# Graph attention on one core: scores as whole fp32 matmuls of 64 rows, with nothing split for them

## The chip, the cores and the metric

The kernel runs on one core of a Trainium2 chip. A core has TensorE (PE in the profile; its weight loads are shown apart as PEld), VectorE (DVE), ScalarE (ACT), GpSimd (POOL) and SyncE (SP), which here only starts DMA transfers. The metric is the device time of one execution in microseconds (us). TensorE writes its results to PSUM; VectorE and ScalarE can read them there.

## What is computed

Eight batches of 1024 nodes with 64 features, one matrix adj of 1024 x 1024 for all of them, everything in fp32:

```python
Q = jnp.einsum('bnc,oc->bno', x, Wq) + bq
K = jnp.einsum('bnc,oc->bno', x, Wk) + bk
V = jnp.einsum('bnc,oc->bno', x, Wv)
score = jnp.einsum('bnc,bmc->bnm', Q, K)
score = jax.nn.softmax(score, axis=1)
score = jnp.einsum('bnm,mc->bnc', score, adj)
out = jnp.einsum('bnm,bmc->bnc', score, V)
x = _layernorm(x + out, axis=-1)
```

The softmax runs over the query nodes (axis 1), so each key node has its own maximum and sum. By associativity the kernel forms adj times x once for all batches, scales its rows by the reciprocal of the sums, multiplies the exponentials with that, and applies Wv last.

## The kernel before

A batch has eight chunks of 128 key nodes. For each chunk, PE makes scores of 128 keys by 1024 queries (two PSUM banks of 512), VectorE takes the negative maximum of each key's row (`maxima`, line 549), and ScalarE the exponential with its sum (`exps`, line 456). Two score buffers exist, so a chunk waits for the exponential of the chunk two before it. Two chunks make a step (`u`), four steps a batch.

The score matmul runs in fp32r, a faster form of fp32 that keeps fewer bits. To keep the accuracy, operands are split in a rounded part (high) and the rest (low), and low parts are put on rows of the array that would stand empty, since a product over 64 features needs only 64 of the 128 rows. `k_split` holds the low part of k in rows 0 to 63 and the high part in rows 64 to 127; q_high and q_low are doubled over both row halves by a DMA (`double_q`). So a chunk is four fp32r matmuls over all 128 rows: two query halves, each with q_high and q_low (lines 289 and 291). The projection (`project`, lines 273 and 275) works the same way with x split over the rows and the weights split in w_high and w_low.

The rounding is on ScalarE (`round_x`, `round_q`, `round_k`), the rest on VectorE (`split_q`, `split_k`, `split_x`), in the loop the split of x on GpSimd (line 693). Every engine has its own program, written by hand, and runs it in order; semaphores join them.

In the head, two batches of scores (eight steps) are interleaved with the eight groups of adj times x (`adj_times_x`, lines 309 to 311: 24 fp32r matmuls a group, over the whole array). After that comes the looped part, a software pipeline: while batch b is aggregated (`aggregate`, line 328), batch b+2 is scored and b+3 projected. `aggregate` uses whole fp32 matmuls that fill 64 columns of the array; chunks of even and odd number go to the two column halves. Per step PE does an aggregation of two chunks, then the scores of two chunks; at the end of a batch come eight small matmuls with Wv (`mix`, line 341). Six batches are scored here; the last two are only aggregated.

Of the kernel before, what the change touches and what calls it, by code (L numbers as in the profile page):

```python
# [6 lines left out]
F32R = mybir.dt.float32r  # L7
# [34 lines left out]
def gnn_resnorm_kernel(nc: bass.Bass, xT, xn, adjT, w_all, out):  # L42
# [14 lines left out]
    with ctx:  # L57
# [10 lines left out]
        weights = sb("weights", [P, P + C + 1])  # L68
        w_raw = weights[:, 0:P]
        wv = weights[:, P:P + C]  # L70
        bias = weights[:, P + C:P + C + 1]
        w_high = sb("w_high", [P, P], F32R)
        w_low = sb("w_low", [P, P], F32R)

        x_raw = sb("x_raw", [P, N])
        x_split = sb("x_split", [P, N], F32R)

        q_high = sb("q_high", [P, 2, N], F32R)
        q_low = sb("q_low", [P, 2, N], F32R)
        k_split = sb("k_split", [P, 2, N], F32R)  # L80
# [51 lines left out]
        x_landed = sem("x_landed")  # L132
        xn_landed = [sem(f"xn_landed{i}") for i in range(4)]
        adj_landed = [sem(f"adj_landed{i}") for i in range(RAW_ADJ)]
        q_doubled = [sem(f"q_doubled{i}") for i in range(2)]
# [8 lines left out]
        w_rounded = sem("w_rounded")  # L144
        x_rounded = sem("x_rounded")
        xn_rounded = sem("xn_rounded")
        adj_rounded = sem("adj_rounded")
        q_rounded = sem("q_rounded")
        k_rounded = sem("k_rounded")
# [3 lines left out]
        w_split = sem("w_split")  # L153
# [4 lines left out]
        q_split = sem("q_split")  # L158
        k_split_done = sem("k_split_done")
# [10 lines left out]
        x_split_done = sem("x_split_done")  # L170
# [9 lines left out]
        FROM_ONE = (k_split_done, residual_added, agg_copied, scores_ready, mixed, centered,  # L180
# [13 lines left out]

        def half_k(h):
            return slice(h * HALF_K, (h + 1) * HALF_K)
# [5 lines left out]
        def _(sp):  # L202
            def load_x(batch):
                for half in range(2):
                    sp.dma_start(x_raw[half * C:(half + 1) * C, :], xT[batch]).then_inc(x_landed, 16)
# [15 lines left out]
            load_x(0)  # L221
# [15 lines left out]
            sp.wait_ge(x_split_done, 3)  # L237
            load_x(3)
            load_adj(6)
            load_adj(7)  # L240
            double_q(2, 0)
# [5 lines left out]
            with sp.Fori(0, LOOPED // 2) as i:  # L247
                for par in range(2):
                    b = i * 2 + par
                    sp.wait_ge(x_split_done, b + HEAD + 2)  # L250
                    load_x(b + HEAD + 2)
                    double_q(b + HEAD + 1, 1 - par)
                    store(b)
            for b in range(LOOPED, LAST):
                if b + HEAD + 1 < B:
                    double_q(b + HEAD + 1, 1 - b % 2)
                store(b)
# [8 lines left out]
        def _(pe):  # L266
            def project(batch):

                pe.wait_ge(x_split_done, batch + 1)
                pe.wait_ge(k_split_done, after(batch * HALVES))  # L270
                for h in range(HALVES):
                    cols = slice(h * BANK, (h + 1) * BANK)
                    nc.tensor.matmul(misc[:, cols], w_high[:, :], x_split[:, cols],  # L273
                                     start=True, stop=False)
                    nc.tensor.matmul(misc[:, cols], w_low[:, :], x_split[:, cols],  # L275
                                     start=False, stop=True).then_inc(projected, 1)

            def score(batch, par, u):

                if u == 0:  # L280
                    pe.wait_ge(q_doubled[par], (batch - par) * 16 + 32)
                    pe.wait_ge(k_split_done, after(batch * HALVES + HALVES))
# [12 lines left out]
            def adj_times_x(group, ks=range(NCH)):  # L295
# [7 lines left out]
                rows = acc[:, (u % Y_BANKS) * BANK:(u % Y_BANKS + 1) * BANK]  # L303
                a, b = adj_high[:, u % ADJ_BUFS, :], adj_low[:, u % ADJ_BUFS, :]
                for k in ks:
# [3 lines left out]
                    nc.tensor.matmul(rows, a[:, ms], xn_high[:, k, :], start=(k == 0), stop=False)  # L309
                    nc.tensor.matmul(rows, a[:, ms], xn_low[:, k, :], start=False, stop=False)  # L310
                    last = nc.tensor.matmul(rows, b[:, ms], xn_high[:, k, :], start=False,  # L311
# [38 lines left out]
            pe.wait_ge(w_split, 1)  # L350
            project(0)
            adj_times_x(0)
            for b in range(HEAD):
                for u in range(STEPS):
# [13 lines left out]
                    if u == 0:  # L368
                        project(b + 1)
# [3 lines left out]
            def batch(b, par, scoring, projecting):  # L373
                for u in range(STEPS):
                    aggregate(b, par, u, acc)
                    if projecting and u == 0:
                        pe.wait_ge(residual_added, after(b))
                        project(b + HEAD + 1)
                    if scoring:
                        score(b + HEAD, par, u)  # L380
                if projecting:
                    pe.wait_ge(k_split_done, after((b + HEAD + 2) * HALVES))
# [28 lines left out]
        def _(act):  # L411
            act.dma_start(weights[:, :], w_all).then_inc(w_landed, 16)

            def round_x(batch):
                act.wait_ge(x_landed, batch * 32 + 32)
                if not isinstance(batch, int) or batch > 0:
                    act.wait_ge(projected, batch * HALVES)
                nc.scalar.activation(x_split[:, :], x_raw[:, :], ACT.Copy).then_inc(x_rounded, 1)  # L418

            def round_q(batch, par):  # L420
                for h in range(HALVES):
                    cols = slice(h * BANK, (h + 1) * BANK)
                    act.wait_ge(projected, batch * HALVES + (h + 1))
                    if not isinstance(batch, int) or batch > 1:

                        act.wait_ge(scores_ready, after((batch - 1) * NCH))
                    nc.scalar.activation(q_high[0:C, par, cols], misc[0:C, cols], ACT.Identity,  # L427
                                         bias=bias[0:C, :]).then_inc(q_rounded, 1)

            def round_k(batch, par):  # L430
                for h in range(HALVES):
                    cols = slice(h * BANK, (h + 1) * BANK)
                    act.wait_ge(projected, batch * HALVES + (h + 1))
                    nc.scalar.activation(k_split[C:P, par, cols], misc[C:P, cols], ACT.Identity,
                                         bias=bias[C:P, :]).then_inc(k_rounded, 1)
# [350 lines left out]
```

## Time and profile before

| | us |
|---|---|
| runs shown: lowest, median, highest | 208.92, 210.08, 212.4 |
| profiled execution: span from first to last instruction | 208.4 |
| PE busy in that span | 197.3 |
| VectorE busy | 140.6 |
| ScalarE busy | 123.6 |
| GpSimd busy | 61.1 |

The span is that of a single profiled execution; the runs are device times without a profile, which also hold what lies around the span. Matmuls are pipelined: an instruction's own duration holds the way through the array, so the distance between two starts tells what one costs in a row of them.

### The profile page before, as it was taken

What the parts mean: (1) busy time and instruction counts of PE and PEld (TensorE: products, weight loads), DVE (VectorE), ACT (ScalarE), POOL (GpSimd) and SP (SyncE); (2) the same over time, 40 slices, a digit from 0 to 9 for tenths busy, and PEclk for the clock granted to TensorE, in tenths of its full rate; (3) what the DMA queues carried; (4) which work ended last, traced back from release to release, by engine and by line L of the source; (5) the groups of instructions that cost most, each with busy time, mean ns of one, the idle gap of its engine ahead of it and who ended that gap; (6) DMA issues with size and microseconds to landing.
All of it is one profiled execution on the core that took longest, in us unless ns stands there. A gap on an engine that the chain in (4) does not pass through costs nothing.

```text
span 208.4 us, 2711 instructions
## 1 busy us (share of the span) xinstructions
PE 197.3 (95%) x870; PEld 121.6 (58%) x870; DVE 140.6 (67%) x295; ACT 123.6 (59%) x193; POOL 61.1 (29%) x46
## 2 busy tenths in 40 slices
PE   7579999999999999999999999999999999999990
PEld 3158888888888855465456546544654653563540
DVE  1479174575258768967968796797889686483175
ACT  3586265763388457694966769496767736651030
POOL 0004404404404021026304901740480035007063
PEclk9958999999999999999999999999999999999996
DMA  6999616209140032200450091046006001000102
GB/s 161 341 328 207 189 42 186 78 0 254 50 94 11 0 101 50 50 3 0 153 99 0 15 213 24 0 125 127 0 3 151 0 3 50 0 3 7 44 2 101
DMA packets 5738, 17.00 MB, mean 82 GB/s; under 512 B 864, under 2 KB 1248, under 8 KB 5728
## 3 DMA queue, kind: packets, MB, share of 16 engines
q1 hardware_dynamic: 5584, 16.78, 29.5%
q10 hardware_dynamic: 144, 0.10, 0.2%
q8 instruction: 5, 0.08, 0.2%
q14 instruction: 5, 0.04, 0.1%
HBM read 10.58 MB, written 2.10 MB: 61 GB/s over the span
## 4 chain that ended last, share of the span: by engine, by line
PE 88%; DVE 4%; DMA 3%; issue 1%; SPq 1%; ACT 1%; POOL 1%; POOLq 0%; DVEq 0%
PE acc L328 25%; PE scores L289 16%; PE scores L291 14%; PE acc L309 7%; PE acc L311 7%; PE acc L310 7%; PE misc L341 7%; PE scores L328 3%; DMA x_nodes<-xn 3%; PE misc L273 2%; PE misc L275 2%; DVE neg_max L549 1%; DVE xn_low L584 1%; DVE x_split L578 1%; DVE stats L657 1%
## 5 line engine op out<-in xcount | busy, mean ns | idle before, releaser
L456 ACT ACTIVATE probs<-scores,neg_max 128x1024 f32<-128x1024 f32 x64 | 71.0, 1113 | 40.0 <-DVE neg_max L549 40.0
L549 DVE TENSOR_REDUCE neg_max<-scores 128x1 f32<-128x1024 f32 x64 | 75.4, 1220 | 24.6 <-PE scores L291 24.6
L328 PE MATMUL acc<-probs,ax_scaled 128*64 128x512 f32 x224 | 53.6, 603 | 0.3 <-POOL ax_scaled L702 0.3
L289 PE MATMUL scores<-q_high,k_split 128*128 128x512 f32 x128 | 52.8, 413 | 0.0
L291 PE MATMUL scores<-q_low,k_split 128*128 128x512 f32 x128 | 50.3, 393 | 0.0
L289 PEld LDWEIGHTS scores<-q_high,k_split 128*128 128x128 f32 x128 | 24.0, 187 | 22.7 <-ACT probs L456 17.6
L727 POOL TENSOR_TENSOR adj_low<-adj_raw,adj_high 128x1024 fp32r<-128x1024 f32 x7 | 16.8, 2395 | 47.1 <-ACT adj_high L445 47.1
L328 PEld LDWEIGHTS acc<-probs,ax_scaled 128*64 128x64 f32 x224 | 13.9, 136 | 25.2 <-issue 24.8
L309 PE MATMUL acc<-xn_high,adj_high 128*128 128x512 f32 x64 | 26.1, 408 | 2.5 <-DVE xn_low L584 2.5
L291 PEld LDWEIGHTS scores<-q_low,k_split 128*128 128x128 f32 x128 | 24.1, 188 | 3.8
L310 PE MATMUL acc<-xn_low,adj_high 128*128 128x512 f32 x64 | 25.9, 404 | 0.0
L311 PE MATMUL acc<-xn_high,adj_low 128*128 128x512 f32 x64 | 25.9, 404 | 0.0
L693 POOL TENSOR_TENSOR x_split<-x_raw,x_split 64x1024 fp32r<-64x1024 f32 x4 | 9.4, 2362 | 42.7 <-ACT x_split L418 42.7
L427 ACT ACTIVATE q_high<-misc,weights 64x512 fp32r<-64x512 f32 x16 | 10.0, 676 | 16.5 <-PE misc L275 16.5
L709 POOL TENSOR_TENSOR cent<-y,moments 128x512 f32<-128x512 f32 x7 | 7.3, 1049 | 40.6 <-DVE moments L570 34.5
L520 DVE COPY ax<-acc 128x512 f32<-128x512 f32 x8 | 5.5, 692 | 17.8 <-PE acc L311 17.7
L341 PEld LDWEIGHTS misc<-weights,agg 128*128 128x128 f32 x128 | 14.9, 191 | 3.0 <-issue 3.0
L309 PEld LDWEIGHTS acc<-xn_high,adj_high 128*128 128x128 f32 x64 | 12.7, 198 | 5.6 <-issue 2.9
L341 PE MATMUL misc<-weights,agg 128*128 128x64 f32 x128 | 15.7, 276 | 0.0
L310 PEld LDWEIGHTS acc<-xn_low,adj_high 128*128 128x128 f32 x64 | 12.7, 199 | 2.7
L311 PEld LDWEIGHTS acc<-xn_high,adj_low 128*128 128x128 f32 x64 | 12.6, 196 | 2.7
L456 ACT ACTIVATION_READ_ACCUMULATOR probs<-scores,neg_max 128x1 f32 x64 | 12.5, 196 | 0.0
(51 smaller groups left out, 167.7 us busy)
## 6 DMA issues: line engine op xcount, KB each, us to landing
x_raw<-xT SPq DMA_DIRECT2D x16, 256.0 KB, 4.1
adj_raw<-adjT SPq DMA_DIRECT2D x8, 512.0 KB, 4.5
x_nodes<-xn SPq DMA_DIRECT2D x4, 512.0 KB, 8.0
q_high<-q_high SPq DMA_DIRECT2D x8, 256.0 KB, 3.8
q_low<-q_low SPq DMA_DIRECT2D x8, 256.0 KB, 4.0
out<-normed SPq DMA_DIRECT2D x7, 256.0 KB, 2.0
out<-y SPq DMA_DIRECT2D x2, 128.0 KB, 1.7
weights<-w_all ACTq DMA_DIRECT2D x1, 96.5 KB, 2.9
```

Source lines behind the costliest of these rows:

```text
L289: nc.tensor.matmul(scores[s][:, cols], keys, q_high[:, par, cols], start=True, stop=False)
L291: last = nc.tensor.matmul(scores[s][:, cols], keys, q_low[:, par, cols], start=False, stop=True)
L309: nc.tensor.matmul(rows, a[:, ms], xn_high[:, k, :], start=(k == 0), stop=False)
L310: nc.tensor.matmul(rows, a[:, ms], xn_low[:, k, :], start=False, stop=False)
L311: last = nc.tensor.matmul(rows, b[:, ms], xn_high[:, k, :], start=False, stop=(k == NCH - 1))
L328: last = nc.tensor.matmul(into[s * C:(s + 1) * C, h * BANK:(h + 1) * BANK], ax_scaled[:, par, 2 * u + s, :], probs[:, par, 2 * u + s, h * ...
L341: last = nc.tensor.matmul(misc[:, k * P:k * P + C], agg[:, k * P:(k + 1) * P], wv, start=True, stop=True)
L427: nc.scalar.activation(q_high[0:C, par, cols], misc[0:C, cols], ACT.Identity, bias=bias[0:C, :]).then_inc(q_rounded, 1)
L456: nc.scalar.activation(probs[:, par, j, :], scores[s][:, :], ACT.Exp, bias=neg_max[:, par, j:j + 1], accum_out=sums[:, par, j:j + 1]).then ...
L549: nc.vector.tensor_reduce(neg_max[:, par, j:j + 1], scores[s][:, :], AX_X, ALU.max, negate=True).then_inc(max_done, 1)
L693: nc.gpsimd.tensor_tensor(x_split[C:P, :], x_raw[C:P, :], bits(x_split[C:P, :]), ALU.subtract).then_inc(x_split_done, 1)
L727: nc.gpsimd.tensor_tensor(adj_low[:, j % ADJ_BUFS, :], adj_raw[:, j % RAW_ADJ, :], bits(adj_high[:, j % ADJ_BUFS, :]), ALU.subtract).then_ ...
```

## The change

A score matmul now takes q and k in whole fp32 over 64 rows. The first 512 queries lie on rows 0 to 63, the others on rows 64 to 127, so the two query halves of a chunk use the two row halves of the array. For that the projection gives, from weights laid out twice, q on the upper and k on the lower rows for one half of the nodes and the other way round for the other half; ScalarE copies both with the bias (`copy_qk`, one instruction of 128 x 512 for each half), and a DMA copies each half of k to the other rows (`double_k`, `k_again`). The projection is in fp32 too, from x as it is loaded; x has two buffers. All splits of w, x, q and k go, with the instructions on ScalarE, VectorE and GpSimd that made them. adj and x_nodes stay split. The core of the diff:

```diff
-            def double_q(batch, par):
-                sp.wait_ge(q_rounded, batch * HALVES + HALVES)
-                sp.dma_start(bits(q_high[C:P, par, :]), bits(q_high[0:C, par, :])).then_inc(q_doubled[par], 16)
-                sp.wait_ge(q_split, batch * HALVES + HALVES)
-                sp.dma_start(bits(q_low[C:P, par, :]), bits(q_low[0:C, par, :])).then_inc(q_doubled[par], 16)
+            def double_k(batch, par):
+                sp.wait_ge(qk_copied, after(batch * HALVES + HALVES))
+                for h in range(HALVES):
+                    sp.dma_start(k_again[rows(h), par, :],
+                                 qk[rows(1 - h), par, h, :]).then_inc(k_doubled[par], 16)
...
             load_adj(1)
-            sp.wait_ge(x_split_done, 1)
-            load_x(1)
+            load_x(1, 1)
             load_adj(2)
-            double_q(0, 0)
+            double_k(0, 0)
             load_adj(3)
-            sp.wait_ge(x_split_done, 2)
-            load_x(2)
-            double_q(1, 1)
+            sp.wait_ge(projected, 1)
+            load_x(2, 0)
+            double_k(1, 1)
             load_adj(4)
...
-            def project(batch):
-                pe.wait_ge(x_split_done, batch + 1)
-                pe.wait_ge(k_split_done, after(batch * HALVES))
+            def project(batch, par):
+                pe.wait_ge(x_landed[par], (batch - par) * 8 + 16)
+                pe.wait_ge(qk_copied, after(batch * HALVES))
                 for h in range(HALVES):
-                    cols = slice(h * BANK, (h + 1) * BANK)
-                    nc.tensor.matmul(misc[:, cols], w_high[:, :], x_split[:, cols],
-                                     start=True, stop=False)
-                    nc.tensor.matmul(misc[:, cols], w_low[:, :], x_split[:, cols],
-                                     start=False, stop=True).then_inc(projected, 1)
+                    last = nc.tensor.matmul(misc[:, h * BANK:(h + 1) * BANK], w_qk[rows(h), :],
+                                            x_half[rows(h), par, :], start=True, stop=True)
+                last.then_inc(projected, 1)
...
                     for h in range(HALVES):
-                        cols = slice(h * BANK, (h + 1) * BANK)
-                        keys = k_split[:, par, j * P:(j + 1) * P]
-                        nc.tensor.matmul(scores[s][:, cols], keys, q_high[:, par, cols],
-                                         start=True, stop=False)
-                        last = nc.tensor.matmul(scores[s][:, cols], keys, q_low[:, par, cols],
-                                                start=False, stop=True)
+                        last = nc.tensor.matmul(scores[s][:, h * BANK:(h + 1) * BANK], keys(par, h, j),
+                                                qk[rows(h), par, h, :], start=True, stop=True)
                     last.then_inc(scores_ready, 1)
...
+            def copy_qk(batch, par, h):
+                act.wait_ge(projected, batch + 1)
+                if not isinstance(batch, int) or batch > 1:
+                    act.wait_ge(scores_ready, after((batch - 1) * NCH))
+                nc.scalar.activation(qk[:, par, h, :], misc[:, h * BANK:(h + 1) * BANK], ACT.Identity,
+                                     bias=bias[:, h:h + 1]).then_inc(qk_copied, 1)
...
             act.wait_ge(w_landed, 16)
-            nc.scalar.activation(w_high[:, :], w_raw, ACT.Copy).then_inc(w_rounded, 1)
-            round_x(0)
+            copy_qk(0, 0, 0)
+            copy_qk(0, 0, 1)
             round_adj(0)
-            round_xn(0)
-            round_xn(1)
-            round_xn(2)
-            round_q(0, 0)
-            round_xn(3)
+            for part in range(XN_PARTS):
+                round_xn(part)
             round_adj(1)
-            round_k(0, 0)
-            round_x(1)
```

Two places show how the instructions stand now. The first is the beginning of ScalarE's program, with the semaphores waited for in brackets. Before (L461 w_high is the rounding of the weights, L418 that of x, L445 that of adj, L440 that of x_nodes):

```order
L412 DMA weights<-w_all 128x193
L461 ACT_TABLE_LOAD
L461 ACTIVATE w_high<-weights 128x128 [waits w_landed]
L418 ACTIVATE x_split<-x_raw 128x1024 [waits x_landed]
L445 ACTIVATE adj_high<-adj_raw 128x1024 [waits ax_copied,adj_landed0]
L440 ACTIVATE xn_high<-x_nodes 128x1024 [waits xn_landed0]
```

And in the changed kernel (L413 is `copy_qk`, L424 rounds adj, L419 rounds x_nodes):

```order
L406 DMA weights<-w_all 128x194
L413 ACT_TABLE_LOAD [waits projected]
L413 ACTIVATE qk<-misc,weights 128x512 [waits w_landed]
L413 ACTIVATE qk<-misc,weights 128x512 [waits projected]
L424 ACTIVATE adj_high<-adj_raw 128x1024 [waits ax_copied,adj_landed0]
L419 ACTIVATE xn_high<-x_nodes 128x1024 [waits xn_landed0]
```

The table load and the two copies now come behind the wait for batch 0's projection, and the rounding of adj and x_nodes behind them; before, the first copies of q stood behind three parts of x_nodes.

The second place is PE in the head, the end of group 1 of adj times x, the first score step and the projection of batch 1. Before:

```order
L311 MATMUL acc<-xn_high,adj_low 128x512
L289 MATMUL scores0<-q_high,k_split 128x512
L291 MATMUL scores0<-q_low,k_split 128x512
L289 MATMUL scores0<-q_high,k_split 128x512
L291 MATMUL scores0<-q_low,k_split 128x512
L289 MATMUL scores1<-q_high,k_split 128x512
L291 MATMUL scores1<-q_low,k_split 128x512
```

And in the changed kernel (L305 ends the group, L285 is the score matmul, L265 the projection, L303 begins the next group):

```order
L305 MATMUL acc<-xn_high,adj_low 128x512
L285 MATMUL scores0<-qk,k_again 128x512
L285 MATMUL scores0<-qk 128x512
L285 MATMUL scores1<-qk,k_again 128x512
L285 MATMUL scores1<-qk 128x512
L265 MATMUL misc<-x_half,weights 128x512 x2
L303 MATMUL acc<-xn_high,adj_high 128x512
```

Eight matmuls of a step have become four, two for each chunk; where they stand between the groups is as before.

## Rows read from the trace of the kernel before

**Rows 1.** The page: busy us, share and instructions of each engine; shares of the chain.
```profile
PE 197.3 (95%) x870; PEld 121.6 (58%) x870; DVE 140.6 (67%) x295; ACT 123.6 (59%) x193; POOL 61.1 (29%) x46
...
PE 88%; DVE 4%; DMA 3%; issue 1%; SPq 1%; ACT 1%; POOL 1%; POOLq 0%; DVEq 0%
```
**Rows 2.** Stretches: length, then busy us and instructions of PE, PEld, DVE, ACT, POOL; clock.
```profile
12.00:75.00 63.00, 62.72 (x266) 51.39 (x268) 39.03 (x43) 35.30 (x52) 17.81 (x8) 0.96 0.42 114
75.00:185.00 110.00, 110.00 (x502) 59.56 (x504) 85.37 (x170) 78.33 (x129) 33.97 (x25) 1.00 0.22 53
```
**Rows 3.** Groups by line and shape: count, busy us, mean ns, idle before and releaser.
```profile
L328 PE MATMUL acc<-probs,ax_scaled 128*64 128x512 f32 x224 | 53.6, 603 | 0.3 <-POOL ax_scaled L702 0.3
...
L541 DVE SCALAR_TENSOR_TENSOR k_split<-misc,weights,k_split 64x512 fp32r<-64x512 f32 x16 | 11.4, 754 | 0.3
L533 DVE SCALAR_TENSOR_TENSOR q_low<-misc,weights,q_high 64x512 fp32r<-64x512 f32 x16 | 11.2, 735 | 0.1
```
**Rows 4.** Chain that ended last, looped part: start us, us, what (L289 and L291 alternate).
```profile
104.15 0.43 PE scores L289
104.58 0.23 PE scores L291
...
105.28 0.24 PE scores L289
...
106.21 1.87 PE acc L328 x8
...
110.16 1.78 PE misc L341 x16
...
113.81 0.43 PE misc L273
...
116.76 1.87 PE acc L328 x8
```
**Rows 5.** Timeline of PE in the head: start us, us, line, operation, tiles, count.
```profile
61.54 0.39 PE L289 MATMUL scores<-q_high,k_split 128*128 128x512 f32 x1
...
63.13 0.39 PE L291 MATMUL scores<-q_low,k_split 128*128 128x512 f32 x1
63.36 0.39 PE L309 MATMUL acc<-xn_high,adj_high 128*128 128x512 f32 x1
```
**Rows 6.** Timeline of the start; in brackets the idle time before and its releaser.
```profile
1.17 1.28 ACT L461 ACT_TABLE_LOAD   x1 [1.17 <-PEq L778]
...
1.47 5.49 PE L349 MATMUL acc<-zeros 128*128 128x512 f32 x6 [1.47 <-DVE zeros L523]
...
7.17 1.06 ACT L445 ACTIVATE adj_high<-adj_raw 128x1024 fp32r<-128x1024 f32 x1 [0.28 <-DMA adj_raw<-adjT]
...
8.26 1.23 DVE L592 TENSOR_TENSOR adj_low<-adj_raw,adj_high 128x1024 fp32r<-128x1024 f32 x1
...
9.48 1.06 ACT L440 ACTIVATE xn_high<-x_nodes 128x1024 fp32r<-128x1024 f32 x1 [1.26 <-DMA x_nodes<-xn]
...
10.57 2.47 DVE L584 TENSOR_TENSOR xn_low<-x_nodes,xn_high 128x1024 fp32r<-128x1024 f32 x2 [1.09 <-ACT xn_high L440]
...
11.94 0.76 PE L309 MATMUL acc<-xn_high,adj_high 128*128 128x512 f32 x1 [2.54 <-DVE xn_low L584]
```
**Rows 7.** Stretch behind the start; the column after POOL is the granted clock.
```profile
12.00:14.00 2.00, 2.00 (x5) 1.61 (x6) 1.94 (x2) 1.99 (x3) 0.00 (x0) 0.50 1.08 361
```
**Rows 8.** Timeline of ScalarE and VectorE in a step of the looped part.
```profile
101.06 1.25 ACT L434 ACTIVATE k_split<-misc,weights 64x512 fp32r<-64x512 f32 x2
101.33 2.36 DVE L549 TENSOR_REDUCE neg_max<-scores 128x1 f32<-128x1024 f32 x2 [0.25 <-PE scores L291]
...
104.73 0.19 ACT L456 ACTIVATION_READ_ACCUMULATOR probs<-scores,neg_max 128x1 f32 x1
```
**Rows 9.** The page's DMA issues: tiles, queue, count, KB each, median us to landing.
```profile
adj_raw<-adjT SPq DMA_DIRECT2D x8, 512.0 KB, 4.5
```

More of the change, by code:

```diff
@@ L131, in gnn_resnorm_kernel @@
         w_landed = sem("w_landed")
-        x_landed = sem("x_landed")
+        x_landed = [sem(f"x_landed{i}") for i in range(2)]
         xn_landed = [sem(f"xn_landed{i}") for i in range(4)]
         adj_landed = [sem(f"adj_landed{i}") for i in range(RAW_ADJ)]
-        q_doubled = [sem(f"q_doubled{i}") for i in range(2)]
+        k_doubled = [sem(f"k_doubled{i}") for i in range(2)]
         out_stored = sem("out_stored")
@@ L193, in ax_count, with rows @@
             return group + (1 + Y_BANKS)
+        def rows(h):
+            return slice(h * C, (h + 1) * C)
         def half_k(h):
@@ L202, in _, with load_x @@
         def _(sp):
-            def load_x(batch):
-                for half in range(2):
-                    sp.dma_start(x_raw[half * C:(half + 1) * C, :], xT[batch]).then_inc(x_landed, 16)
+            def load_x(batch, par):
+                sp.dma_start(x_half[:, par, :], xT[batch]).then_inc(x_landed[par], 16)
             def load_adj(j):
@@ L302, in adj_times_x @@
                 pe.wait_ge(ax_copied, group + 1)
-                rows = acc[:, (u % Y_BANKS) * BANK:(u % Y_BANKS + 1) * BANK]
+                into = acc[:, (u % Y_BANKS) * BANK:(u % Y_BANKS + 1) * BANK]
                 a, b = adj_high[:, u % ADJ_BUFS, :], adj_low[:, u % ADJ_BUFS, :]
@@ L308, in adj_times_x @@
                     ms = slice(k * P, (k + 1) * P)
-                    nc.tensor.matmul(rows, a[:, ms], xn_high[:, k, :], start=(k == 0), stop=False)
-                    nc.tensor.matmul(rows, a[:, ms], xn_low[:, k, :], start=False, stop=False)
-                    last = nc.tensor.matmul(rows, b[:, ms], xn_high[:, k, :], start=False,
+                    nc.tensor.matmul(into, a[:, ms], xn_high[:, k, :], start=(k == 0), stop=False)
+                    nc.tensor.matmul(into, a[:, ms], xn_low[:, k, :], start=False, stop=False)
+                    last = nc.tensor.matmul(into, b[:, ms], xn_high[:, k, :], start=False,
                                             stop=(k == NCH - 1))
@@ L381, in batch @@
                 if projecting:
-                    pe.wait_ge(k_split_done, after((b + HEAD + 2) * HALVES))
+                    pe.wait_ge(qk_copied, after((b + HEAD + 2) * HALVES))
                 else:
@@ L475, in _, with batch @@
                         round_adj(b * STEPS + u + 2)
-                    if u == 0:
-                        round_q(b + 1, (b + 1) % 2)
-                    if u == 1:
-                        round_k(b + 1, (b + 1) % 2)
-                    if u == 2:
-                        round_x(b + 2)
+                    if u < HALVES:
+                        copy_qk(b + 1, (b + 1) % 2, u)
                     exps(b, b, u)
-            def batch(b, par, scoring, projecting, splitting):
+            def batch(b, par, scoring, projecting):
                 for u in range(STEPS):
@@ L489, in batch @@
                         nc.scalar.activation(agg[:, :], acc[:, :], ACT.Copy).then_inc(agg_copied, 1)
-                    if projecting and u == 0:
-                        round_q(b + HEAD + 1, 1 - par)
-                    if projecting and u == 1:
-                        round_k(b + HEAD + 1, 1 - par)
-                    if splitting and u == 3:
-                        round_x(b + HEAD + 2)
+                    if projecting and u < HALVES:
+                        copy_qk(b + HEAD + 1, 1 - par, u)
                     if scoring:
@@ L730, in _, with batch @@
             divide_ax(0, 0)
-            def batch(b, par, splitting, following):
+            def batch(b, par, following):
                 if following:
@@ L743, in _ @@
                 for par in range(2):
-                    batch(i * 2 + par, par, True, True)
+                    batch(i * 2 + par, par, True)
             for b in range(LOOPED, LAST):
-                batch(b, b % 2, b + HEAD + 2 < B, b + 1 < LAST)
+                batch(b, b % 2, b + 1 < LAST)
             ks = half_k(0)
```

137 lines of the change are left out of this document (36 added, 101 removed).

## Prediction

> **What bounds the kernel now.** I read the page's busy shares first, then its chain that ended last, then single stretches. TensorE (PE) is busy 95% of the span and holds 88% of the chain [rows 1]; by stage, its busy time fills the head (12 to 75 us) and the looped part (75 to 185 us) to within 0.3 us [rows 2]. So what VectorE, ScalarE or GpSimd save is worth nothing until it shortens PE's own row of work or lets that row start earlier. Three places must be priced: the looped part, the head, and the start before 11.94 us.
>
> A step of the looped part is read in the chain [rows 4]. The aggregation (line 328) takes 1.87 us for four whole fp32 matmuls of 512 columns. The two chunks of scores that follow take 2.06 us (104.15 to 106.21): eight fp32r records, the first 0.43, the others some 0.23. The first is 0.20 longer because the array goes from column halves to the whole array. PE never stands still in between. In the head the same eight records take 1.82 us (61.54 to 63.36), since the products with adj around them also use the whole array and nothing changes mode [rows 5].
>
> **What the change removes and does not remove.** VectorE loses the q and k splits (11.2 and 11.4 us [rows 3]) and the x splits, ScalarE and GpSimd lose the rounding and splitting of x. All of it lay beside a busy PE, so I price it at nothing. Left is PE's row, the start, and what SyncE now loads in another order.
>
> **A score step.** Eight fp32r records become four fp32 matmuls, two for each half of the rows. The aggregation is the nearest row: also four fp32 matmuls of 512 columns, also in two halves of the array (of columns there). Its 224 records are two for each of 112 matmuls, with a mean of 603 ns; yet eight of them take only 1.87 us, so the two halves do run side by side [rows 3, 4]. If row halves do the same, a score step costs 1.87 us with its change of mode in it; the loads ahead of it have 128 columns instead of 64, so I take 1.90. The upper bound is 2.07 (another 0.20 for the change of mode).
>
> **The looped part.** Per batch: two plain steps go from 2.06 to 1.90, so 0.16 less each. The step with the projection goes from 2.95 (113.81 to 116.76 [rows 4]) to 1.90 + 0.94 (half of 1.87, for two matmuls) = 2.84, so 0.11 less. The last step is followed by the mixing matmuls (line 341), which use the whole array: until now no change of mode, from now on one of 0.20, so 1.90 + 0.20 - 2.06 = 0.04 more. The sum is 0.39 less a batch, over six batches 2.3 us. Not all of it can be had. From the start of the first maximum to the end of the second exponential of a step 3.59 us pass (101.33 to 104.92 [rows 8]); the second score buffer is written again at 105.28 [rows 4], 0.36 later, so a step that is 0.16 shorter leaves hardly any margin, and the mixing waits for a copy that stands behind these exponentials on ScalarE. I take 1.7 us less. The bounds: with 1.87 a step and nothing lost 3.1 less (0.19 + 0.19 + 0.14 - 0.01, six times), with 2.07 a step 1.7 more.
>
> **The head.** Eight score steps stand between products with adj. Each now changes the mode twice. From 1.82 to 1.90 + 0.20 for the whole-array record behind it: 0.28 more, times eight 2.2 us, of which the last step hides 0.1 in the 0.3 us that PE waits there for ax_scaled [rows 3]. So 2.1 more, between 0.4 (1.87 and no 0.20) and 3.6 (2.07 + 0.20).
>
> The Trainium skill ("TensorEngine Tiling (Array Packing)", Key Properties) says that a change of tiling mode drains TensorE. By that rule the head pays for all sixteen new changes, as summed above; the head's own rows have no such change and show no gap. Without any drain the third rival below would follow.
>
> **The start.** Here ScalarE's order decides. Before, its table load ran at 1.17 us while nothing was there to do; in the new order it stands behind the wait for the projection, and behind it two copies of q and k, the rounding of adj, and only then the rounding of x_nodes. Followed along [rows 6]: the warm-ups end at about 6.95 (1.47 + 5.49). Projection 0.94: 7.9. Table load 1.28: 9.2. Two copies 1.25 (the pair of line 434 [rows 8]): 10.4. Rounding adj until VectorE can start, 8.26 - 7.17 = 1.09: 11.5. VectorE's adj_low 1.23: 12.8. From the first xn_low to the first product, 11.94 - 10.57 = 1.37: 14.1. That is 2.2 us later than 11.94. If the projection runs at half the clock it takes 1.87 instead, and the start is 3.1 later. I take 2.5. The x_nodes loads, on which this chain hung before, are now early. Behind the start PE runs at half its clock (0.50 from 12 to 14 us [rows 7]) after a pause of 2.5 us [rows 6]; 0.50 is the level of 1.2 GHz. The pause will now be about 6 us long, and the half-clock stretch may be an estimated 1 us dearer or cheaper.
>
> **SyncE.** Loading x takes one DMA instead of two and no longer waits for a split. But the copy of k for batch 1 waits for the second q/k copy, which stands one step later on ScalarE, and adj 4 is loaded behind it. An adj load takes 4.5 us to land [rows 9]; what hides it and the later start of the load is a group of adj times x with its score step on PE (24 x 0.23 + 1.9 = 7.4 us); if that cover is too short, ScalarE's rounding of adj 4, GpSimd's split and PE's group 4 come late. I take zero, at worst 1 us.
>
> **The sum.** 2.5 (start) + 2.1 (head) - 1.7 (looped part) = 2.9 us more on the profiled span of 208.4: 211.3. The median of the runs shown is 210.08, so 1.7 us lie around that span; the change does not touch them: 213.0. From the last scored batch on (185 us) nothing changes. With the bounds the sum lies between 1.5 less (2.2 + 0.4 - 3.1 - 1.0) and 10.4 more (3.1 + 3.6 + 1.7 + 1 + 1), so 208.6 to 220.5; all at one end is unlikely.
>
> **Rivals.** First: the halves overlap only in part. A matmul is two records, and the program gives both of one half before both of the other. Were they started strictly in that order, a step of four matmuls would take five slots of some 0.47 (1.87 / 4) instead of four: 0.47 x 32 steps = 15 us, 228. Against it: the aggregation has the same order in its column halves, so what that order costs is in its 1.87 already; row halves would have to behave differently from column halves. Chance 0.06.
>
> Second, on the other side of "no change": the row halves do not run side by side at all, so a score step takes twice 1.87. 1.87 x 32 + 0.94 x 8 projections = 67 us, 280. The point at which this decides is low: 0.04 us more a step than I take makes the kernel over 2% slower (1.3 / 32). No row of before has row halves, so chance 0.06.
>
> Third: changing into and out of row halves costs nothing. Then a step is 1.87 less the 0.20: about 1.7. In the head 8 x (1.7 - 1.82) = 1.0 less; in the looped part the exponentials' 3.59 us and the second chunk's start hold a whole step above 3.59, at an estimated 3.75 (half way) against 3.93 (1.87 + 2.06), so 24 x 0.18 = 4.3 less. With the start 2.5 - 1.0 - 4.3 = 2.8 less: 207.3. For it: rows of the looped part pay only 0.20 for a change. Against: they do pay it, each time. Chance 0.10.
>
> **The numbers.** My forecast, that PE's row stays as long as it was and the start gets longer, has 0.78: 213.0, its own range 209.5 to 218. The range asked for is 209.0 to 218.0; outside are the first two rivals, the lower part of the third and a thin end of mine. 2% (4.2 us) is about what a measurement of this kernel can tell from no change. Slower by more: both slow rivals and a quarter of my own, 0.31. Faster by more: part of the third, 0.04. Within: 0.65.
>
> **What would show it.** In the new profile, eight score records in about 1.9 us, with the record behind them 0.43; ScalarE's table load after 8 us and the first product with adj near 14.4; head some 2 us longer, a batch of the looped part some 0.3 us shorter; VectorE and ScalarE much idler. A start near 12, or score steps clearly under 1.8 or over 2.1, would make the prediction wrong.

## The result and the profile after

| us | before | changed |
|---|---|---|
| runs shown: lowest, median, highest | 208.92, 209.53, 212.4 | 212.96, 213.57, 215.35 |
| span of the profiled execution | 208.4 | 212.3 |
| PE busy | 197.3 | 198.6 |
| VectorE / ScalarE / GpSimd busy | 140.6 / 123.6 / 61.1 | 112.7 / 105.7 / 52.2 |

The changed kernel takes 1.021 times as long as the one before, with a 95% interval of 1.0155 to 1.0265: it is slower, and whether by more than 2% stays open. The page of the changed kernel, against [rows 1]: busy time and instructions, shares of the chain, and one of the two groups of score matmuls.

```profile
PE 198.6 (94%) x870; PEld 93.9 (44%) x870; DVE 112.7 (53%) x258; ACT 105.7 (50%) x168; POOL 52.2 (25%) x42
...
PE 93%; DVE 3%; ACT 1%; issue 1%; DVEq 0%; ACTq 0%
...
L285 PE MATMUL scores<-qk,k_again 64*128 64x512 f32 x128 | 65.2, 621 | 0.0
```

VectorE lost 27.9 us of work, ScalarE 17.9, GpSimd 8.9, and PE none (1.3 more). The chain lies on PE even more than before (93% instead of 88%). Of VectorE's splits that are gone, the chain of before holds in its head one piece, 1.22 us of x_split at 70.93; PE waited 0.28 us behind it (the first aggregation, 74.91).

Where the 3.9 us of span went is read from the starts of PE's stages in the two traces:

| PE's stages, us | before | changed | difference |
|---|---|---|---|
| until the first product with adj | 11.94 | 13.90 | +1.96 |
| first two groups of adj, to the first score | 13.56 | 13.94 | +0.38 |
| head's score steps, to the first aggregation | 49.41 | 51.52 | +2.11 |
| looped part, to the aggregation of batch 6 | 110.01 | 109.07 | -0.94 |
| rest | 23.51 | 23.84 | +0.33 |

These rows are the first score and the first aggregation, of the kernel before and then of the changed one (the first product is in [rows 6] and below):

```profile
25.50 0.39 PE L289 MATMUL scores<-q_high,k_split 128*128 128x512 f32 x1
...
74.91 0.65 PE L328 MATMUL acc<-probs,ax_scaled 128*64 128x512 f32 x2 [0.28 <-POOL ax_scaled L702]
...
27.84 0.69 PE L285 MATMUL scores<-qk,k_again 64*128 64x512 f32 x1
...
79.36 1.08 PE L322 MATMUL acc<-probs,ax_scaled 128*64 128x512 f32 x4 [0.18 <-POOL ax_scaled L621]
```

The start, in the timeline of the changed kernel; the rows answer to [rows 6].

```profile
6.63 1.13 PE L265 MATMUL misc<-x_half,weights 64*128 64x512 f32 x4
7.86 1.28 ACT L413 ACT_TABLE_LOAD   x1 [7.86 <-PE misc L265]
9.15 1.26 ACT L413 ACTIVATE qk<-misc,weights 128x512 f32<-128x512 f32 x2
10.31 1.05 ACT L424 ACTIVATE adj_high<-adj_raw 128x1024 fp32r<-128x1024 f32 x1
...
11.40 1.23 DVE L532 TENSOR_TENSOR adj_low<-adj_raw,adj_high 128x1024 fp32r<-128x1024 f32 x1 [9.75 <-ACT adj_high L424]
12.54 4.62 DVE L528 TENSOR_TENSOR xn_low<-x_nodes,xn_high 128x1024 fp32r<-128x1024 f32 x4
...
13.90 0.76 PE L303 MATMUL acc<-xn_high,adj_high 128*128 128x512 f32 x1 [6.14 <-DVE xn_low L528]
```

ScalarE does nothing for 7.86 us and then loads its table; table, copies, adj, VectorE's two splits and PE hang on each other without a gap. Before, the bracket at the first product held 2.54 us, now 6.14. The stretches behind it, as in [rows 7] (the column after POOL is the granted clock):

```profile
12.00:14.00 2.00, 0.10 (x1) 0.13 (x1) 2.00 (x3) 2.00 (x3) 0.00 (x0) 0.50 0.39 124
...
18.00:20.00 2.00, 2.00 (x6) 1.53 (x5) 0.00 (x0) 0.00 (x0) 1.39 (x1) 0.50 0.00 0
20.00:22.00 2.00, 2.00 (x10) 1.64 (x9) 0.00 (x0) 0.00 (x0) 0.00 (x0) 1.00 0.80 249
```

PE runs at 1.2 GHz (0.50) until about 20 us, six records in 2 us where ten fit later. This is one execution: its mean granted clock is 0.965, and two of the other three runs of the changed kernel, at 0.972 and 0.977, have spans of 211.1 and 210.9 us. In the head, the chain of the changed kernel (start us, us, what) against [rows 5]:

```profile
43.71 0.23 PE acc L305
43.94 1.92 PE scores L285 x8
45.85 0.43 PE acc L303
46.28 0.23 PE acc L304
...
51.52 1.49 PE scores L285 x6
```

The score step takes 1.92 where it took 1.82, and the first product behind it 0.43 where it took 0.23. Each of the two changes of mode costs 0.20: a score step that follows the projection, which uses row halves too, takes only 1.72 (100.67 below), 0.10 less than the eight fp32r records. A whole step takes 7.58 (43.94 to 51.52) where it took 7.25. The looped part, against [rows 4], one batch in the chain, from its first aggregation to that of the next batch:

```profile
97.74 1.87 PE acc L322 x8
99.61 1.06 PE misc L265 x4
100.67 1.72 PE scores L285 x8
102.39 1.87 PE acc L322 x8
104.25 2.12 PE scores L285 x8
...
108.25 1.92 PE scores L285 x8
...
112.03 2.10 PE scores L285 x8
114.13 1.93 PE misc L335 x16
116.06 1.87 PE acc L322 x8
```

Projection and score step are 2.78 (before 2.95). The other three score steps are 2.12, 1.92 and 2.10; in the batch from 93.46 to 111.94 of the kernel before they are 2.13, 2.06 and 2.09. So of these only the middle one got shorter, and the mixing takes 1.93 instead of 1.78. What is in the 0.2 us between 1.92 and 2.12 shows in the timeline of the step at 104.25, around the second chunk:

```profile
101.58 2.35 DVE L498 TENSOR_REDUCE neg_max<-scores 128x1 f32<-128x1024 f32 x2 [0.84 <-PE scores L285]
...
104.72 0.59 PE L285 MATMUL scores<-qk,k_again 64*128 64x512 f32 x1
...
105.00 0.20 ACT L435 ACTIVATION_READ_ACCUMULATOR probs<-scores,neg_max 128x1 f32 x1
...
105.25 0.18 PEld L285 LDWEIGHTS scores<-qk,k_again 64*128 64x128 f32 x1 [0.76 <-ACT probs L435]
...
105.25 0.69 PE L285 MATMUL scores<-qk,k_again 64*128 64x512 f32 x1
...
105.78 0.59 PE L285 MATMUL scores<-qk,k_again 64*128 64x512 f32 x1
```

ScalarE empties the buffer at 105.20; records here stand 0.43 apart, so PE would have gone on at 105.15. It comes 0.10 late, and its weight load, which otherwise is done during the record before, now stands ahead of it, another 0.10 (the next record follows 0.53 later). From the start of the first maximum to the end of the second exponential 3.62 us pass (101.58 to 105.20), as much as the 3.59 before, although VectorE and ScalarE have less to do; what is left of the margin of 0.36 us is 0.05.

### The profile page after: what moved, and what is told of

Same layout as the page of the kernel before. It is cut to its first block, busy times and chain, and to the rows that moved or that the text cites. A ratio compares the mean times of both kernels' runs of the same rounds, so it can differ in the third digit from the quotient of the medians.

```text
span 212.3 us, 2605 instructions
## 1 busy us (share of the span) xinstructions
PE 198.6 (94%) x870; PEld 93.9 (44%) x870; DVE 112.7 (53%) x258; ACT 105.7 (50%) x168; POOL 52.2 (25%) x42
## 4 chain that ended last, share of the span: by engine, by line
PE 93%; DVE 3%; ACT 1%; issue 1%; DVEq 0%; ACTq 0%
PE scores L285 30%; PE acc L322 24%; PE acc L303 8%; PE acc L304 7%; PE acc L305 7%; PE misc L335 7%; PE misc L265 4%; PE scores L322 3%; PE acc L343 2%; ACT qk L413 1%; DVE adj_low L532 1%; DVE stats L584 1%; DVE xn_low L528 1%; ACT adj_high L424 0%; DVE moments L588 0%
## 5 line engine op out<-in xcount | busy, mean ns | idle before, releaser
L285 PE MATMUL scores<-qk,k_again 64*128 64x512 f32 x128 | 65.2, 621 | 0.0
L285 PE MATMUL scores<-qk 64*128 64x512 f32 x128 | 65.2, 621 | 0.0
L303 PE MATMUL acc<-xn_high,adj_high 128*128 128x512 f32 x64 | 27.1, 423 | 6.1 <-DVE xn_low L528 6.1
L646 POOL TENSOR_TENSOR adj_low<-adj_raw,adj_high 128x1024 fp32r<-128x1024 f32 x7 | 17.4, 2486 | 49.9 <-ACT adj_high L424 49.9
L285 PEld LDWEIGHTS scores<-qk 64*128 64x128 f32 x128 | 20.5, 185 | 20.7 <-ACT probs L435 17.5
L285 PEld LDWEIGHTS scores<-qk,k_again 64*128 64x128 f32 x128 | 20.5, 185 | 18.7 <-ACT probs L435 9.4
L305 PE MATMUL acc<-xn_high,adj_low 128*128 128x512 f32 x64 | 25.9, 404 | 0.0
L413 ACT ACTIVATE qk<-misc,weights 128x512 f32<-128x512 f32 x16 | 10.9, 687 | 21.2 <-PE misc L265 21.1
L303 PEld LDWEIGHTS acc<-xn_high,adj_high 128*128 128x128 f32 x64 | 12.7, 198 | 14.8 <-issue 12.2
L305 PEld LDWEIGHTS acc<-xn_high,adj_low 128*128 128x128 f32 x64 | 12.7, 199 | 2.9
L424 ACT ACTIVATE adj_high<-adj_raw 128x1024 fp32r<-128x1024 f32 x8 | 8.4, 1055 | 7.2 <-DVE ax L486 7.2
```

Source lines behind the costliest of these rows:

```text
L285: last = nc.tensor.matmul(scores[s][:, h * BANK:(h + 1) * BANK], keys(par, h, j), qk[rows(h), par, h, :], start=True, stop=True)
L303: nc.tensor.matmul(into, a[:, ms], xn_high[:, k, :], start=(k == 0), stop=False)
L305: last = nc.tensor.matmul(into, b[:, ms], xn_high[:, k, :], start=False, stop=(k == NCH - 1))
L413: nc.scalar.activation(qk[:, par, h, :], misc[:, h * BANK:(h + 1) * BANK], ACT.Identity, bias=bias[:, h:h + 1]).then_inc(qk_copied, 1)
L424: nc.scalar.activation(adj_high[:, group % ADJ_BUFS, :], adj_raw[:, group % RAW_ADJ, :], ACT.Copy).then_inc(adj_rounded, 1)
L646: nc.gpsimd.tensor_tensor(adj_low[:, j % ADJ_BUFS, :], adj_raw[:, j % RAW_ADJ, :], bits(adj_high[:, j % ADJ_BUFS, :]), ALU.subtract).then_ ...
```

## Experiments

**The table load.** A tiny ScalarE instruction that waits for the weights alone was put first:

```diff
             act.wait_ge(w_landed, 16)
+            nc.scalar.activation(table_mark[:, :], bias[:, 0:1], ACT.Copy)
             copy_qk(0, 0, 0)
```

> The changed kernel with one tiny extra ScalarE instruction ahead of the first copy of q and k, which waits for the weights alone, so that the table load runs at about 1.2 us and no longer behind the wait for the projection. Theory (the start's chain on ScalarE decides): the first product with adj comes 1.28 us earlier, at 12.6 instead of 13.90, and the whole kernel is 1.3 us (or up to 1.9, if the half-clock stretch behind it gets shorter too) faster than the changed kernel: 211.7 to 212.3. Rival (the x_nodes or adj loads would hold the start anyway, or the later start is hidden behind them): the first product stays at 13.9, no gain.

Measured 212.19 us, 1.011 of before (1.006 to 1.016). The timeline of ScalarE and PE:

```profile
1.18 1.28 ACT L441 ACT_TABLE_LOAD   x1 [1.18 <-PEq L698]
...
7.13 1.26 ACT L414 ACTIVATE qk<-misc,weights 128x512 f32<-128x512 f32 x2 [2.95 <-PE misc L266]
...
11.88 0.76 PE L304 MATMUL acc<-xn_high,adj_high 128*128 128x512 f32 x1 [4.80 <-DVE xn_low L530]
```

The copies now follow the projection at once. The first product is 2.02 us earlier: 1.28 from the table, and 0.68 because in this execution the projection itself began at 5.95 instead of 6.63. The rival is out. The median is 1.4 us lower than that of the changed kernel (213.57), by the ratios to before (1.021 and 1.011) some 2 us. The table's 1.28 us lie in this gain. How much more comes with the clock (the first two groups of adj take 12.62 us here instead of 13.94) can't be told from the scatter between executions.

**ScalarE's order at the start.**

```diff
-            act.wait_ge(w_landed, 16)
-            copy_qk(0, 0, 0)
-            copy_qk(0, 0, 1)
             round_adj(0)
             for part in range(XN_PARTS):
                 round_xn(part)
             round_adj(1)
+            act.wait_ge(w_landed, 16)
+            copy_qk(0, 0, 0)
+            copy_qk(0, 0, 1)
```

> The changed kernel with ScalarE's start in another order: adj 0, the four parts of x_nodes and adj 1 are rounded first, the two copies of q and k come behind them. Theory: nothing is left ahead of the rounding of adj but its load; adj 0 should have landed near 5.5 us and the first part of x_nodes near 7, so the first product with adj starts at 9.5 to 10.5, 3.5 to 4.4 us earlier than in the changed kernel, and the pause of PE before it shrinks from 6.1 to 2 or 3 us, so that the half-clock stretch (13.9 to 20) may vanish, another 2.5 to 3. Time 206.5 to 210, that is the same as or faster than the kernel before. Rival (the loads hold the start as they did in the kernel before): the first product near 11.9, 211.5. Second rival (the copies now come late for the first scores): PE waits ahead of the first score step, and the gain is given back there.

Measured 209.12 us, 0.9975 of before (0.9938 to 1.0011): nothing is left of the loss. In the timeline of PE the first product with adj starts at 9.86, earlier than in the kernel before, and the second group waits:

```profile
7.40 1.06 ACT L419 ACTIVATE xn_high<-x_nodes 128x1024 fp32r<-128x1024 f32 x1 [1.23 <-DMA x_nodes<-xn]
...
9.86 0.47 PE L303 MATMUL acc<-xn_high,adj_high 128*128 128x512 f32 x1 [2.42 <-DVE xn_low L528]
...
16.14 0.50 PE L303 MATMUL acc<-xn_high,adj_high 128*128 128x512 f32 x1 [0.59 <-POOL adj_low L646]
```

The granted clock stays at full level in this execution, which saves the half-clock stretch too:

```profile
12.00:14.00 2.00, 2.00 (x10) 1.69 (x9) 1.46 (x2) 1.76 (x3) 0.29 (x1) 1.00 0.75 299
```

The start is the larger half of the loss (1.96 + 0.38 us of 3.84), and it belongs to ScalarE's order, not to the matmuls. The new order gives back more than the start had lost: the first product is 4.04 us earlier than in the changed kernel and 2.08 earlier than before. Those 2.08 are a gain that the first order hid: x_nodes have landed at 7.40 instead of 9.48 [rows 6], and in the changed kernel SyncE loads x with one DMA instead of two and starts the x_nodes loads at 1.67 instead of 2.62; that this is the whole reason was not tried by itself. The first scores were not held up: they begin at 21.80 instead of 27.84.

**The head without changes of mode.** In `score`, for batches 0 and 1 only:

```diff
...
+                        if isinstance(batch, int) and batch < HEAD:
+                            nc.tensor.matmul(scores[s][:, cols], xn_high[:, j, 0:P], xn_high[:, h, :],
+                                             start=True, stop=False)
+                            last = nc.tensor.matmul(scores[s][:, cols], xn_high[:, j, 0:P], xn_low[:, h, :],
+                                                    start=False, stop=True)
...
```

> The changed kernel, but the scores of the head (batches 0 and 1, eight steps) are made by eight fp32r matmuls over all 128 rows as in the kernel before, from x_nodes as stand-in operands, so these two batches' scores are not those of the reference. Head's changes of mode are gone, the looped part is that of the changed kernel. Theory (a change of mode costs about 0.2 us each way in the head): a step of the head goes from 7.58 back to 7.25, so 8 x 0.33 = 2.6 us less, 211.0; the score step itself from 1.92 to 1.82 and the group of adj behind it from 5.66 to 5.44. Rival (the head waits for something else, such as GpSimd's split of adj): steps stay near 7.6 and the time near 213.6.

The chain in the head:

```profile
43.29 0.23 PE scores L287
...
45.10 0.23 PE acc L310
...
50.54 0.23 PE scores L287
```

A step is 7.25 us again (43.29 to 50.54), 0.33 less than in the changed kernel, without a longer record at either border. GpSimd does not hold it. The whole came to 212.31 us in one execution, 1.3 less, not 2.6, and so did the head of the trace (50.20 us from the first score to the first aggregation, instead of 51.52): only the five steps between two groups of adj without a projection got shorter. The two with a projection got 0.1 longer. The projection is still in row halves, so both changes of mode remain around it, and the scores beside it are whole-array records of 1.82 us instead of 1.72. The last step got 0.1 longer too.

**Only one row half.**

```diff
-                        last = nc.tensor.matmul(scores[s][:, h * BANK:(h + 1) * BANK], keys(par, h, j),
-                                                qk[rows(h), par, h, :], start=True, stop=True)
+                        last = nc.tensor.matmul(scores[s][:, h * BANK:(h + 1) * BANK], keys(par, 0, j),
+                                                qk[rows(0), par, 0, :], start=True, stop=True)
```

> The changed kernel, but both score matmuls of a chunk use rows 0 to 63 (the same q and k twice, so the scores of the second 512 queries are not those of the reference). The number and size of matmuls is the same, but nothing lies beside them on the other row half. Theory (the row halves do run side by side in the changed kernel): a chunk goes from 0.86 to 1.72 us, 64 x 0.86 = 55 us more, near 269. Rival (they were not side by side, and a K of 64 rows is cheaper by itself): a score step stays at 1.9 and the time at 213.6.

Measured 266.75 us, 53.2 more. The chain has

```profile
126.23 3.63 PE scores L285 x8
```

where the changed kernel has 1.92. So row halves run side by side as fully as column halves do: 3.63 - 1.92 is 1.71 us more for the two chunks of a step, 0.86 us a chunk.

**A shorter chain to the buffers.**

```diff
-nc.vector.tensor_reduce(neg_max[:, par, j:j + 1], scores[s][:, :], AX_X, ALU.max,
+nc.vector.tensor_reduce(neg_max[:, par, j:j + 1], scores[s][:, 0:BANK], AX_X, ALU.max,
...
```

> The changed kernel with VectorE's maxima taken over the first 512 of a chunk's 1024 queries only, so the maximum is not the reference's. The chain from a chunk's scores over maximum and exponential to the next use of its buffer gets some 0.5 us shorter, nothing on PE changes. Theory (the looped part gains little because the second chunk of every other step comes to its buffer a little before ScalarE has emptied it, and then pays the wait and a weight load that was not done ahead): the steps of 2.12 and 2.10 us go to 1.92, a batch from 18.39 to 18.0, six batches 2.3 us less, with the head's steps unchanged at 7.58; near 211.3. Rival (2.12 is what PE itself needs there): no step changes, time near 213.6.

Measured 211.59 us in one execution. The score steps of a batch in the chain:

```profile
103.72 1.92 PE scores L285 x8
...
107.51 1.92 PE scores L285 x8
...
111.29 1.92 PE scores L285 x8
```

All three are 1.92, though nothing on PE was touched; the chain from the first maximum to the second exponential is 0.5 us shorter (3.09). A batch takes 17.93 (aggregation to aggregation, 97.14 to 115.07) where the changed kernel takes 18.32 and the kernel before 18.48. The looped part is 106.70 us long: 3.3 less than before, of which the changed kernel keeps 0.94. The other 2.4 are the waits for the buffers.

**Toward a faster version.** On top of the reordered start, VectorE splits adj 1:

```diff
+            dve.wait_ge(adj_rounded, 2)
+            nc.vector.tensor_tensor(adj_low[:, 1, :], adj_raw[:, 1, :], bits(adj_high[:, 1, :]),
+                                    ALU.subtract).then_inc(second_adj_split, 1)
             copy_ax(0)
...
-            for j in range(1, NCH):
+            for j in range(2, NCH):
```

> The version with ScalarE's start reordered (adj 0, x_nodes, adj 1, then the copies of q and k), and VectorE instead of GpSimd makes the low part of adj 1 (1.23 us instead of 2.4). In the reordered version the second group of adj starts at 16.14 although the first ends at about 15.4. Theory (PE waits there for GpSimd's split): the second group starts at 15.3 to 15.4 and everything behind it 0.8 us earlier, 0.8 us less than the reordered version, 208.3. Rival (the load of adj 1 is what is late): the gap stays and the time at 209.1.

Median 209.28 us, 0.9936 (0.9893 to 0.9978). In its trace the first score starts at 20.96 instead of 21.80, so the gap is gone as expected. The median did not follow (209.12 for the version before it). By the ratios to before (0.9936 and 0.9975) the gain would be the expected 0.8 us, but their intervals overlap, so the times leave it open. The runs lie in two groups: four of ten at 207.33 to 207.50 with a mean granted clock of 0.993 to 0.996, the others at 209.26 and above with 0.973 to 0.988. The profiled one, like that of the version before it, is of the kind with the clock up.

Then the projection was put between the two chunks of a batch's first score step:

```diff
                 for s in range(2):
+                    if s and between:
+                        between()
...
-                    if projecting and u == 0:
-                        pe.wait_ge(residual_added, after(b))
-                        project(b + HEAD + 1, 1 - par)
+                    def between():
+                        pe.wait_ge(residual_added, after(b))
+                        project(b + HEAD + 1, 1 - par)
                     if scoring:
-                        score(b + HEAD, par, u)
+                        score(b + HEAD, par, u, between if projecting and u == 0 else None)
```

> The previous version, and in the looped part the projection stands between the two chunks of a batch's first score step instead of ahead of both. PE's work is the same; the first chunk's scores come 0.95 us earlier, so ScalarE has both buffers empty earlier for the next step. Theory (waiting for the exponentials, not PE's own work, makes one step in two 0.2 us longer): the step behind the projection goes from 2.12 to 1.92, later ones at best as well, 0.2 to 0.4 a batch, in five batches 1 to 2 us less than the previous version, 206.5 to 207.5. Rival (VectorE's work on the batch before, up to about 100.7 in the changed kernel's trace, holds the first maximum anyway): no gain.

Median 208.07 us, 0.9856 (0.9798 to 0.9914). The chain of one batch:

```profile
94.35 1.06 PE scores L290 x4
95.41 0.86 PE misc L268 x4
96.27 0.86 PE scores L290 x4
...
98.99 1.92 PE scores L290 x8
...
102.78 2.10 PE scores L290 x8
...
106.75 1.92 PE scores L290 x8
```

Of the two longer steps one is left; a batch takes 18.11 (92.41 to 110.52) instead of 18.32. The looped part takes 108.05 us, 1.05 less than in the previous version (109.10), within the 1 to 2 us expected. The median lies above the expected range (206.5 to 207.5); in the profiled execution PE runs at half clock behind its first pause.

Last, two more warm-ups:

```diff
-WARM_UPS = 3
+WARM_UPS = 5
```

> The previous version (start reordered, adj 1 split by VectorE, projection between two chunks) with five instead of three warm-up matmuls on zeros ahead of the first projection; the output is not touched. In the previous version PE pauses 2.3 us before the first product with adj (10.20), and its granted clock is at 0.50 there in the profile, while the version before it, with nearly the same pause, kept 1.00; its runs fall into two groups, 207.3 to 207.5 and 209.3 to 209.7. Theory (the pause lets the clock fall in some executions and not in others, at a cost of some 2 us): two more warm-ups take 1.7 to 2 us, the pause shrinks to under 0.8, the granted clock stays at 1.00 through the first group in the profile, and the runs lie together, 206.3 to 206.8. Rival (the two groups have another cause): the median stays near 208.1, with both groups. If the warm-ups last past 10 us, they delay the start themselves: 208 or more.

Median 206.91 us, 0.9860 (0.9824 to 0.9897), and all six runs within 206.62 to 207.05, where those of the version before it lay between 206.44 and 209.71. (The two were measured on different chips; the kernel before scatters about alike on both, 209.09 to 212.07 and 208.16 to 211.43.) In the profile the projection lasts until the first product, and the granted clock stays up:

```profile
10.00:12.00 2.00, 2.00 (x11) 1.62 (x10) 1.95 (x2) 1.68 (x2) 0.00 (x0) 1.00 1.02 415
```

The ratio to before is that of the previous version, so what this edit shows is the spread. It has the lowest median of all versions and is 1.4% faster than the kernel before, which is clear of the noise but less than 2%.

What the kernel before has from the warm-ups alone was measured too (the same edit of one line):

> The kernel before, with five instead of three warm-up matmuls and nothing else. It tells how much of the last version's gain the kernel before could have had without the change. Before, PE pauses 2.5 us ahead of the first product with adj (11.94), whose half-clock stretch then costs about 2.5 us (13.56 us for two groups of adj instead of 11.06 at full clock). If two more warm-ups end near 8.5 to 9 us and the projection behind them near 10, the pause shrinks to about 2 us and the stretch may shrink or go: 207.5 to 209. If the pause is still long enough for the clock to fall, nothing changes: 210.1. The theory that the change's own gain in the looped part is real (about 1 us a kernel, more with the projection between the chunks, against 2.1 lost in the head) says that it does not get below 207.

Median 209.18 us, 0.996 (0.993 to 0.999). Its first product still starts at 11.52, after a pause of 2.16 us, and the clock still falls behind it:

```profile
12.00:14.00 2.00, 2.00 (x6) 1.53 (x6) 1.83 (x2) 2.00 (x4) 0.00 (x0) 0.50 1.07 354
```

So some 2.3 us lie between the two kernels with five warm-ups (206.91 and 209.18). They are not the change's alone: the faster version also has the new order of ScalarE's start, the split of adj 1 on VectorE and the moved projection. What the last two would give the kernel before was not tried.

## Why the prediction came close, and where it missed

The forecast was 213.0, the median 213.57; the direction, and the two places that cost, were as argued. That the two times lie so close is in part luck. The forecast was 2.9 us more, and 4.0 were measured (3.8 by the table of stages); it was added to 210.08, the median of the three runs known then, and with a fourth run that median is 209.53. Of its terms the start was put 0.5 too high and the saving in the looped part 0.8 too high, and 0.4 and 0.3 us came from two terms put at nothing, so the errors cancel in part. By its steps:

- **What other engines save is worth nothing.** So it was, as far as the chain shows: 54.7 us less work on three engines, PE's busy time 1.3 us longer, and the chain to the score buffers no shorter (3.62 us). The earlier landing of x_nodes (2.08 us) was hidden behind ScalarE's order.
- **A score step of 1.90.** Measured 1.92 where nothing waits. The row halves overlap fully (3.63 on one half). The first and second rivals are out.
- **The head, 2.1 us more.** Measured 2.11, from the first score to the first aggregation. Steps without a projection are 0.33 longer, 0.28 was predicted; with a projection 0.29; the last one is 0.09 shorter, where 0.18 longer was predicted, since it hides in the wait for ax_scaled. So the sum fits better than its parts. With whole-array scores in the head the 0.33 goes, except beside the projection. The Trainium skill's rule that a change of tiling mode drains TensorE ("TensorEngine Tiling (Array Packing)", Key Properties) agrees with these rows: the score step takes 1.92 with a change ahead of it and 1.72 without, the record behind it 0.43 instead of 0.23. The third rival is out.
- **The start, 2.5 us more.** Measured 1.96, with the chain in the very order predicted; the projection ran at full clock here (1.13 with its way through the array), which was the lower case of 2.2. The table alone is 1.28 of it; the whole order lowered the median by 4.5 (213.57 to 209.12; beside their own runs of before, 1.021 to 0.9975).
- **The half-clock stretch, 0 with 1 us either way.** 0.38 in this execution, and 0.14 to 0.43 in the four traces that keep this start (two groups of adj take 13.70 to 13.99 us, before 13.56). That is inside the bound, but the bound is not safe: over all versions the two groups take 11.06 to 13.99 us, and four runs of the changed kernel alone have spans of 210.9 to 212.4 us, at mean granted clocks of 0.977 to 0.965.
- **The looped part, 1.7 us less: this term was mis-sized.** It assumed that PE's own work gets 2.3 us shorter and waiting takes 0.6 back. With the chain cut, the looped part is 3.3 us shorter than before (where two of the three plain steps were 2.13 and 2.09, not 2.06); the waits take 2.4 back, and 0.94 is left. The margin was read rightly as gone, but what a wait costs once it is gone was not known: 0.1 for being late and 0.1 for a weight load that could not go ahead, in two of four steps.
- **SyncE, 0.** Group 4 of adj starts without a gap (45.85, right behind the score step).
- **The rest, 0.** 0.33 us longer. Up to the end of the last VectorE instruction the rest is as long as before (21.36 us); the 0.33 lie behind it, where the last output is stored (2.48 us instead of 2.15). They stand in the traces of the first three experiments and the fifth as well (2.4 to 2.5) and are gone where VectorE splits adj 1 (2.1 to 2.2); the cause stays open.

## What to carry to other kernels

A matmul of half the rows in whole fp32 costs, two side by side, about what the split fp32r form costs, so on this TensorE-bound kernel the change frees other engines and hardly any time in the loop; its price is in the borders, 0.2 us at each change between half-array and whole-array work. Look for the first instruction of each engine in the new order: the table load and the roundings that came to stand behind a wait cost 1.96 us, more than the 0.94 that the loop brought, and hid an earlier landing of x_nodes. When a loop gets faster on its busiest engine, count the margin of the next chain first: the gain went into 0.2 us waits, and moving one piece of work between two chunks gave part of it back.

## What was not expected of the hardware

- A wait that ends 0.1 us too late cost 0.2: the load of the next weights (0.18 us in the rows) otherwise lies beside the running matmul, and behind a late wait it does not.
- Whether PE runs at half clock behind a pause differs between executions of nearly the same start. After pauses of 2.42, 2.53 and 2.31 us (bracket at the first product with adj) the granted clock stayed at 1.00 twice and fell to 0.50 once. With the pause filled by two more warm-ups the runs lay within 0.43 us of each other; what exactly decides it was not tried.
